# Summing the two rotated halves of q by accumulating DMAs instead of swap sends and a GpSimd addition, with new instruction orders

## The diff under test

The sends from SP, `q_swapped`, `qT` and the sum on POOL go. POOL waits until `q_turned` is written and issues two DMAs that add the sin plane of one half of the partitions onto the cos plane of the other half, in place. `attend` reads plane 0 of `q_turned` and waits for these DMAs. As `q_turned` is now read by `attend`, VectorE may write it again for group u only after the `attend` of group u-3 (before: after POOL's sum of u-3).

```diff
-            def swap_q(u):
-                s = u % 3
-                sp.wait_ge(q_turned_done, count(u))
-                sp.dma_start(q_swapped[0:P // 2, s], q_turned[P // 2:P, s, 1]).then_inc(q_swapped_in[s], 16)
-                sp.dma_start(q_swapped[P // 2:P, s], q_turned[0:P // 2, s, 1]).then_inc(q_swapped_in[s], 16)
...
             def add_q(u):
                 s = u % 3
-                pool.wait_ge(q_swapped_in[s], 32 * (u // 3 + 1))
-                if u >= 3:
-                    pool.wait_ge(num_filled, count_last(u, 3))
-                nc.gpsimd.tensor_tensor(qT[:, s], q_turned[:, s, 0], q_swapped[:, s], ALU.add).then_inc(qT_done, 1)
+                pool.wait_ge(q_turned_done, count(u))
+                nc.gpsimd.dma_start(q_turned[0:P // 2, s, 0], q_turned[P // 2:P, s, 1],
+                                    accum_op=ALU.add).then_inc(q_summed[s], 16)
+                nc.gpsimd.dma_start(q_turned[P // 2:P, s, 0], q_turned[0:P // 2, s, 1],
+                                    accum_op=ALU.add).then_inc(q_summed[s], 16)
...
             def turn_q_unit(u):
...
                 if u >= 3:
-                    dve.wait_ge(qT_done, count(u, 3))
+                    dve.wait_ge(num_filled, count_last(u, 3))
...
             def attend(u, j=None):
-                pe.wait_ge(qT_done, count(u))
+                pe.wait_ge(q_summed[u % 3], 32 * (u // 3 + 1))
                 pe.wait_ge(kvs_done, count(u))
                 for t in tiles_of(j):
-                    last = nc.tensor.matmul(p_num[:, t, 0:NW], qT[:, u % 3, t * P:(t + 1) * P],
+                    last = nc.tensor.matmul(p_num[:, t, 0:NW], q_turned[:, u % 3, 0, t * P:(t + 1) * P],
                                             kvs[:, u % 2, t // TPB], start=False, stop=(t % TPB == TPB - 1))
```

The list of calls of every engine is in a new order. Loads of x come earlier, `final_sum` on POOL comes later, with one more wait in `add_bias` (for `ob_done` of group u-2). Two stretches of the orders, POOL's at groups 3 to 6 and VectorE's at the end:

```diff
-            add_q(3)
             sum_outer(3)
+            pow2(2)
             add_k(4)
-            pow2(2)
             add_q(4)
             add_bias(1)
-            final_sum(1)
-            pow1(6)
+            add_q(5)
             sum_outer(4)
+            pow1(7)
             add_k(5)
+            final_sum(0)
             pow2(3)
             add_bias(2)
-            add_q(5)
-            final_sum(2)
-            pow1(7)
+            final_sum(1)
+            add_q(6)
...
+            invert(14)
+            divide(14)
+            mask_kv(15)
+            quantise_if_wide(12, is_small)
+            conv_tap(15, 0)
             add_lepe(14)
-            conv_tap(15, 0)
             gate(14)
             conv_tap(15, 1)
             conv_tap(15, 2)
-            quantise_if_wide(13, is_small)
             residual(14)
-            mask_kv(15)
+            invert(15, 0)
             stats2(14)
-            invert(15, 0)
             divide(15, 0)
             invert(15, 1)
+            quantise_if_wide(13, is_small)
             divide(15, 1)
```

On TensorE the last group is split as before, with `project_g` ahead of `transpose_t1`:

```diff
-            ffn(12, is_small, (v_done, count(15)))
-            attend(15, 0)
-            attend(15, 1)
+            attend(15, j=0)
+            project_g(15, (t2_done, count_last(14)), j=0)
+            attend(15, j=1)
+            project_g(15, (x2_done, count_last(14)), j=1)
             transpose_t1(15, (kvs_done, count(15)), j=0)
-            project_g(15, (t2_done, count_last(14)), j=0)
+            ffn(13, is_small, (yb_done, count(12)))
             transpose_t1(15, (q_turned_done, count(15)), j=1)
-            ffn(13, is_small, (yb_done, count(12)))
-            project_g(15, (x2_done, count_last(14)), j=1)
```

More of the change, by code:

```diff
@@ L196, in build @@
         q_turned_done = sem("q_turned_done")
-        q_swapped_in = [sem(f"q_swapped_in{n}") for n in range(3)]
+        q_summed = [sem(f"q_summed{n}") for n in range(3)]
         k_turned_done = sem("k_turned_done")
@@ L272, in turn_h2, with load_first_x @@
                              transpose=True).then_inc(h2T_in[s], 16)
-            for j in range(BPU):
+            def load_first_x(j):
                 half = slice(TPB * j, TPB * (j + 1))
                 sp.dma_start(xs[:, 0, half], x[0][:, half]).then_inc(x_first[j], 16)
+            load_first_x(0)
+            load_first_x(1)
+            load_x(1)
             sp.dma_start(ident[:], ident_c).then_inc(ident_in, 16)
             sp.dma_start(turn_k_narrow[:], turn_k_c).then_inc(turn_k_in, 16)
-            load_x(1)
@@ L307, in _ @@
[L307 to L312, removed]
             load_x(10)
             load_x(11)
+            store(0)
+            store(1)
+            turn_h2(5)
             load_x(12)
+            store(2)
             turn_h2(6)
+            store(3)
+            store(4)
             load_x(13)
+            turn_h2(7)
+            load_x(14)
+            turn_h2(8)
@@ L318, in _ @@
+            load_x(15)
             store(5)
-            swap_q(9)
-            turn_h2(7)
             store(6)
[L322 to L325, removed]
+            turn_h2(9)
+            turn_h2(10)
             store(7)
[L327 to L330, removed]
+            turn_h2(11)
+            turn_h2(12)
             store(8)
-            turn_h2(10)
-            swap_q(14)
-            turn_h2(11)
@@ L486, in _ @@
             var_eps1(1)
+            var_eps1(2)
             norm1(1)
+            var_eps1(3)
             move_v(0)
-            var_eps1(2)
             move_hT(1)
@@ L496, in _ @@
             move_hT(2)
+            norm1(3)
             conv_outer(1)
+            var_eps1(4)
             conv_middle(1)
-            norm1(3)
+            var_eps1(5)
+            move_hT(3)
             move_v(2)
-            move_hT(3)
-            var_eps1(4)
+            norm1(4)
+            norm1(5)
             var_eps2(0)
+            conv_outer(2)
             conv_middle(2)
-            conv_outer(2)
             norm2(0)
-            norm1(4)
             move_v(3)
+            move_hT(4)
+            conv_middle(3)
+            conv_outer(3)
             act.wait_ge(w_ready, 1)
@@ L526, in _ @@
             move_y(1)
[L527 to L537, removed]
+            norm1(6)
+            move_v(5)
+            norm2(2)
+            var_eps1(7)
+            move_hT(6)
@@ L538, in _ @@
+            conv_outer(5)
+            conv_middle(5)
+            var_eps2(3)
+            quantise_if_small(2, is_small)
+            norm1(7)
+            move_y(2)
             norm2(3)
+            move_hT(7)
             move_v(6)
-            var_eps1(7)
+            quantise_if_small(3, is_small)
             conv_middle(6)
+            var_eps1(8)
+            var_eps2(4)
             conv_outer(6)
-            quantise_if_small(3, is_small)
-            norm1(7)
-            var_eps2(4)
@@ L560, in _ @@
+            var_eps1(10)
+            move_hT(9)
             round_identity()
-            var_eps1(9)
+            move_y(5)
             conv_middle(8)
+            var_eps1(11)
+            var_eps2(6)
             conv_outer(8)
[L564 to L568, removed]
+            move_v(9)
             norm2(6)
-            move_v(9)
-            var_eps1(10)
+            norm1(10)
+            conv_outer(9)
@@ L572, in _ @@
             conv_middle(9)
-            conv_outer(9)
-            var_eps1(11)
             quantise_if_small(6, is_small)
-            norm1(10)
+            move_hT(10)
+            move_y(6)
             var_eps2(7)
-            move_y(6)
-            move_hT(10)
+            var_eps1(12)
+            move_v(10)
+            norm1(11)
             norm2(7)
[L581 to L584, removed]
+            move_hT(11)
+            norm1(12)
@@ L585, in _ @@
+            var_eps1(13)
+            quantise_if_small(7, is_small)
             conv_outer(10)
-            quantise_if_small(7, is_small)
-            var_eps1(13)
-            move_hT(11)
             var_eps2(8)
             move_y(7)
-            norm1(12)
+            conv_middle(10)
             move_v(11)
             norm2(8)
+            move_hT(12)
+            norm1(13)
+            quantise_if_small(8, is_small)
+            conv_middle(11)
             conv_outer(11)
-            move_hT(12)
@@ L777, in _ @@
             pow2(4)
-            add_q(6)
+            add_q(7)
+            pow1(8)
+            pow1(9)
+            sum_outer(6)
+            add_k(7)
+            pow2(5)
             add_bias(3)
-            pow1(8)
+            final_sum(2)
             final_sum(3)
[L782 to L786, removed]
-                add_q(t - 2)
-                final_sum(t - 5)
-                pow1(t)
-                sum_outer(t - 2)
+            sum_outer(7)
@@ L791, in _ @@
+            add_q(8)
+            add_k(8)
+            add_bias(4)
+            pow2(6)
+            pow1(10)
+            pow1(11)
+            final_sum(4)
+            sum_outer(8)
             add_k(9)
+            add_q(9)
             pow2(7)
-            pow1(11)
-            add_bias(6)
-            add_q(9)
+            add_q(10)
+            add_bias(5)
             pow1(12)
-            final_sum(6)
```

(292 more changed lines are left out.)

324 lines of the change are left out of this document (149 added, 175 removed).

## The program it belongs to

```python
x = x + attn(layernorm(x));  x = x + ffn(layernorm(x))
# attn, h = layernorm(x):
q = h @ Wq.T;  k = h @ Wk.T;  v = h @ Wv.T;  g = h @ Wg.T
q = q * cos + rotate_half(q) * sin;  k = k * cos + rotate_half(k) * sin
kv = einsum('bshd,bshe->bhde', k, v);  ksum = k.sum(axis=1);  vsum = v.sum(axis=1)
num = einsum('bshd,bhde->bshe', q, kv) * scale + vsum
den = einsum('bshd,bhd->bsh', q, ksum) * scale + seq_len
o = (num / den + conv5(v)) * g;  return o @ Wo.T
# ffn: y = (fp8(h2 / s_in) @ fp8(kernel / s_k)) * (s_in * s_k) + bias
```

## Baseline

| | before |
|---|---|
| median of three runs | 165.68 us (165.59 to 165.69) |
| span of the profiled execution, first to last instruction | 163.9 us |
| TensorE matmul busy | 151.8 us (93%) |
| VectorE busy | 147.5 us (90%) |
| POOL busy | 136.4 us (83%) |
| ScalarE busy | 125.6 us (77%) |
| share of 16 DMA engines, SP's queue | 33.5% |
| chain that ended last | PE 53%, DVE 25%, issue 11%, ACT 5%, POOL 3%, DMA 2% |

### Its profile

The page is one execution under the profiler, slowest core; times in us unless marked ns, Lnnn a source line. Parts: engine busy times, 40 slices in busy tenths (PEclk is TensorE's granted clock), DMA queues, the critical chain, the costliest instruction groups (busy, mean ns, idle before and its releaser), DMA issues.

```text
span 163.9 us, 3671 instructions
## 1 busy us (share of the span) xinstructions
PE 151.8 (93%) x1047; PEld 123.2 (75%) x1047; DVE 147.5 (90%) x275; ACT 125.6 (77%) x344; POOL 136.4 (83%) x164
## 2 busy tenths in 40 slices
PE   7899999999999999999999999999999999996830
PEld 2377789778878788887979777988888798875510
DVE  1378999999999999999999999999999989999814
ACT  4669581968898888889899798799576976666880
POOL 1467686968999798999999799989879969797991
PEclk9999999999999999999999999999999999999985
DMA  4912430040261527142741715452140402313305
GB/s 149 304 69 64 88 91 18 2 96 4 56 169 34 132 63 216 42 123 74 191 167 32 192 34 157 110 155 61 41 130 0 98 4 59 103 31 86 142 1 192
DMA packets 16390, 15.51 MB, mean 95 GB/s; under 512 B 8944, under 2 KB 10352, under 8 KB 16368
## 3 DMA queue, kind: packets, MB, share of 16 engines
q1 hardware_dynamic: 15936, 14.99, 33.5%
q10 hardware_dynamic: 432, 0.26, 0.5%
HBM read 5.02 MB, written 4.19 MB: 56 GB/s over the span
## 4 chain that ended last, share of the span: by engine, by line
PE 53%; DVE 25%; issue 11%; ACT 5%; POOL 3%; DMA 2%; DVEq 0%; ACTq 0%; POOLq 0%
DVE acc L985 7%; PE bank L1357 6%; PE bank L1301 6%; PE bank L1292 5%; PE bank L1319 5%; PE bank L1272 5%; PE bank L1281 5%; PE p_num L1330 5%; PE p_num L1338 5%; PE bank L1347 3%; PE bank L1309 3%; DVE st L948 3%; DVE x L1037 2%; DVE st L1047 2%; PE bank L1264 2%
## 5 line engine op out<-in xcount | busy, mean ns | idle before, releaser
L985 DVE SCALAR_TENSOR_TENSOR acc<-bank,columns,acc 128x510 f32<-128x510 f32 (+1 forms) x48 | 34.5, 719 | 0.4 <-ACT outer L408 0.2
L378 ACT ACTIVATE h<-xs,nmr,rs 128x128 f32<-128x128 f32 x64 | 26.3, 483 | 1.9 <-POOL nmr L669 1.8
L436 ACT ACTIVATE h<-x,nmr,rs 128x128 bf16<-128x128 f32 x60 | 24.7, 483 | 2.8 <-POOL nmr L680 2.2
L722 POOL TENSOR_TENSOR acc<-acc,outer 128x508 f32<-128x508 f32 x16 | 20.3, 1271 | 4.7 <-DVE acc L985 4.7
L666 POOL TENSOR_TENSOR rs<-ve,minus_half 128x4 f32<-128x4 f32 (+1 forms) x17 | 16.7, 979 | 6.8 <-ACT ve L369 6.8
L677 POOL TENSOR_TENSOR rs<-ve,minus_half 128x4 f32<-128x4 f32 (+1 forms) x17 | 16.6, 978 | 6.7 <-ACT ve L427 6.6
L970 DVE TENSOR_TENSOR k_turned<-bank,turn_k 128x1024 f32<-128x1024 f32 x16 | 19.5, 1218 | 2.3 <-PE bank L1281 2.1
L706 POOL TENSOR_TENSOR qT<-q_turned,q_swapped 128x512 f32<-128x512 f32 x16 | 20.4, 1277 | 0.6 <-DMA q_swapped<-q_turned 0.6
L713 POOL TENSOR_TENSOR k<-k_turned 128x512 f32<-128x512 f32 x16 | 20.4, 1274 | 0.5 <-DVE k_turned L970 0.5
L1319 PEld LDWEIGHTS bank<-v,k 128*128 128x128 f32 x128 | 16.6, 190 | 4.6 <-issue 4.1
L958 DVE TENSOR_TENSOR q_turned<-bank,turn_q 128x1024 f32<-128x1024 f32 x16 | 19.4, 1214 | 0.0
(11 more groups left out here) (78 smaller groups left out, 333.4 us busy)
## 6 DMA issues: line engine op xcount, KB each, us to landing
q_swapped<-q_turned SPq DMA_DIRECT2D x32, 128.0 KB, 2.4
xs<-in_x_dram SPq DMA_DIRECT2D x15, 256.0 KB, 3.5
out_dram<-ob SPq DMA_DIRECT2D x15, 256.0 KB, 2.3
xs<-in_x_dram SPq DMA_DIRECT2D x2, 128.0 KB, 2.8
turn_q<-in_turn_q_dram SPq DMA_DIRECT2D x1, 256.0 KB, 3.8
out_dram<-ob SPq DMA_DIRECT2D x2, 128.0 KB, 1.7
h2T<-h SPq DMA_TRANSPOSE x14, 2.4
w_qk<-in_w_qk_dram ACTq DMA_DIRECT2D x1, 128.0 KB, 2.9
```

The source lines that it names most:

```text
L378: last = nc.scalar.activation(h[:, s, t], xs[:, u % NX, t], ACT.Identity, scale=rs1[:, s, t:t + 1], bias=nmr1[:, s, t:t + 1])
L436: last = nc.scalar.activation(h2[:, s3, t], x2[:, u % 4, t], ACT.Identity, scale=rs2[:, s, t:t + 1], bias=nmr2[:, s, t:t + 1])
L985: nc.vector.scalar_tensor_tensor(out=part, in0=p_vT[:, :, lo + off:hi + off], scalar=conv_w[:, k:k + 1], in1=part, op0=ALU.mult, op1=ALU.a ...
```

## Timing with the edit

The kernel now needs 2.2% more time.

The changed kernel takes 169.22 us (168.97 to 169.38), the one before 165.63 us beside it. The ratio is 1.0221 with a 95% interval of 1.0209 to 1.0234: 2.2% slower, where 0.7% faster had been forecast.

A forecast was written before the change was run, and what follows sets the result against it. TensorE and VectorE together were taken to bound the kernel in steady state. From 165.68 us, 0.8 off the tail, 0.3 off the start and nothing in the middle gave 164.6 us, range 162.6 to 169.5.

The forecast's parts named there:

- TensorE and VectorE hold the middle and relief of POOL gives nothing there: Steady state, 40 to 80 us: TensorE busy 39.74 and VectorE 39.64 of 40 us, so some tenths to gain at most.
- the two issues cost POOL 0.94 us, as on SP, and its load falls: POOL, each group: two DMA issues at SP's 0.47 us replace a 1.28 us sum; load falls from 8.3 to 8.0 us.
- the rival way: POOL, each group: issues at 0.98 us each, 9.0 us needed, 9.2 with waits, kernel about 170 us; chance of slower 0.37.
- the new lists call the sum early, so a landing of 3 to 4 us is covered: TensorE's wait before attend: the sum is called further ahead, so a DMA landing of 3 to 4 us is hidden.
- the middle gives and loses nothing: Steady-state middle: products and VectorE operations of a group stay as they are, so a change of nothing was taken.
- the tail gives 0.8 us and the start 0.3: Both ends: 0.8 us saved in the tail, with the last group's kv mask and inversion earlier, and 0.3 at the start.

## Review

### Why the prediction was wrong

**The outcome and its main cause.** The change made the kernel 2.2% slower, 169.22 us against 165.63. The main cause is the new orders of the engines' lists: with all work for the sum of q taken out of both kernels, the new orders took 167.93 us and the old ones 165.84, so 2.1 to 2.3 of the 3.6 us are theirs alone. The rest, 1.3 us, is what POOL's time for the DMA issues, 1.79 us a group, costs in these orders. With no DMAs and a POOL addition of 1.80 us in their place the kernel took 169.60 us, all of the loss and a little more. The orders have a part in this too. A POOL addition of 1.28 us, as long as the one that was replaced, took the new orders from 167.93 to 168.90 us, while leaving that work out of the old orders gained nothing. So holding POOL for longer than the old addition did is worth only 0.3 to 0.7 us.

**That TensorE and VectorE hold the middle and relief of POOL gives nothing there: right.** In the kernel before, TensorE was busy 99.53 of the 100 us from 40 to 140. With the sum and the sends left out of the old orders the time did not move (ratio 1.0001, 0.9986 to 1.0015), though POOL had some 14 us less to do in that stretch. So in those orders taking the sum off POOL had nothing to win.

**That the two issues cost POOL 0.94 us, as on SP, and its load falls: wrong, by almost a factor of two.** SP's 0.47 us for an issue is no guide to POOL's (and SP's second send of a group took 0.60). POOL's busy time rose from 136.4 to 144.7 us although 20.4 us of additions had gone, which is 1.79 us a pair. The Trainium skill, DMA: Bandwidth & Descriptors, section "SWDGE vs HWDGE vs iDMA", says that for DMAs issued from GpSimd its own cores compute the descriptors in software. The trace fits that, as POOL shows 0.9 and 1.1 us for the two issues of a group and its next instruction is longer too. The Trainium skill, DMA: Bandwidth & Descriptors, section "Anatomy of one DMA — SWDGE (gpsimd) path", calls descriptor generation a small, variable part of a DMA's fixed cost. Here an issue held POOL for 0.90 us, and a pair for longer than the addition that it was to save. The measurement decides, though no run shows how much of the 0.90 us is descriptor generation.

**That an issue might cost POOL 0.98 us, so that it needs 9.0 us a group and the kernel takes 170 us (the rival way): the price was near, most of the path to the time was wrong.** The issues cost 0.90 us each. That this is near 0.98 is chance: it was taken from POOL's power operation, with which an issue shares nothing that a row shows, and 0.98 is the mean of two shapes (1.02 and 0.70 us) and not the smallest. And 1.79 us of POOL's time a group, put into the old orders without any DMA, cost 1.2 us and not 4: ratio 1.0069 (1.0052 to 1.0085). Between 40 and 140 us POOL then was busy 96.7 of 100 us, and TensorE still 99.5. POOL came near its limit and did not become the bound. The measured time lies close to the 170 us of this way by luck, as the larger part of it came from the orders.

**That the new lists call the sum early, so a landing of 3 to 4 us is covered: right, and it had a price that was left out.** The DMAs landed after 3.2 us in the median, and no wait of TensorE for them is left. How much the early calls are worth shows when they are missing: with the accumulating DMAs in the old orders, attend waited 8.2 us for them in sum, up to 3.69 at once, and the kernel took 181.78 us. So the new orders win back 12.6 us against that, and this is why they were needed. The forecast took them as free.

**That the middle gives and loses nothing: this is the step that failed.** It rested on the engines' loads, and not on where each call stands. In the middle TensorE got through 697 products instead of 714, which at 0.14 us each is 2.4 of the 3.6 us. It stood for 2.8 of 100 us instead of 0.5, and 2.5 of these in front of the fp8 products, which wait for the norm of h2, a transposing DMA and the quantisation. Over the whole run these waits were 5.0 us, 0.4 before. Without any sum of q they were still 4.3 us, and TensorE stood for 2.1 us in the middle: so the larger part comes with the orders and not with the DMAs. With five of these products one entry later in TensorE's list, and nothing else changed, the kernel took 167.70 us instead of 169.22 and these waits fell to 2.2 us. That places 1.5 us. Part of the lateness is in the transposing DMA itself: in the new orders without any sum of q the quantisation waited 3.6 us for it and the slowest landed after 4.4 us, against 0.9 us and 2.5 us in the old orders. Why it lands later there, and what the rest of the orders costs, was not taken apart.

**That the tail gives 0.8 us and the start 0.3: wrong.** From the start of the last group's attend to the end are 14.4 us before (149.50 to 163.9) and 15.2 after (152.15 to 167.3). The last-but-one group's fp8 products wait 1.68 us for their quantised input in the tail, where they waited 0.44. At the start, the table of q's angles is loaded behind more of x. It was issued at 5.91 us instead of 3.10 and landed at 10.85, and the first turn of q began at 10.95 instead of 10.3 us. By 40 us TensorE had done 230 products instead of 232, so the start cost some 0.3 us.

**The traffic.** With the new orders and the same bytes sent by plain DMAs from SP the kernel took 168.12 us, with no transfers of q 167.93, and the intervals of the ratios overlap. So plain traffic is not a cause. The accumulating DMAs are heavier: beside them the transposing DMA of h2 landed after 2.8 us in the median, with plain sends or none after 2.4. Accumulating DMAs without POOL's time were not tried. But POOL's time alone already gives the whole loss, so little is left for them.

### What to carry to other kernels

Here POOL was 92% busy beside two engines at 98 to 99%, and it was not the bound. Before finding another home for an engine's work, leave that work out altogether and see whether the time moves; here it moved by nothing. Price a DMA issue by the engine that issues it, and look at the instruction behind it as well. When a change needs new orders, cost the orders as a change of their own: run them once with the disputed work left out, and look in the waits for the engine that sets the pace.

### What the runs showed of the hardware

An accumulating DMA of 128 KB within SBUF, half the partitions onto the other half, landed 3.2 us after its issue in the median and 5.6 at most; plain sends of the same size from SP took 2.3 to 2.4. The Trainium skill, DMA: Bandwidth & Descriptors, section "Anatomy of one DMA — SWDGE (gpsimd) path", gives 2.0 us plus bytes over 436 GB/s for a DMA issued from GpSimd. By that an estimate for 128 KB is 2.3 us. The accumulating ones, which go this way, took 0.9 us more.

For the same 4.20 MB the accumulating DMAs kept the 16 DMA engines busy for half as long again as plain sends, 16.7% of the span against 11.1%. Other transfers landed later beside them: the stores of the result after 2.9 us in the median instead of 2.3, and the transposing DMA after 2.8 instead of 2.4, both in the same orders and beside plain sends or none.

TensorE's clock made the late landing dearer. In the old orders with accumulating DMAs TensorE was busy 0.86 of the 4 us from 48 to 52, and the granted clock then was one half (1.2 GHz) from 52 to 56 us:

```profile
48.00:52.00 4.00, 0.86 (x4) 0.86 (x5) 1.12 (x3) 1.51 (x5) 3.90 (x6) 0.76 0.60 163
52.00:54.00 2.00, 2.00 (x11) 2.00 (x11) 0.61 (x3) 0.00 (x0) 0.82 (x1) 0.50 0.69 104
54.00:56.00 2.00, 2.00 (x7) 0.77 (x6) 1.76 (x3) 0.84 (x4) 0.00 (x0) 0.50 0.17 27
```

The eight products of attend took 2.18 us there, and 1.17 at 63.28 in the same trace. So the wait of 3.69 us in one piece cost more than its own length. After the change the four waits in the middle, 2.5 us in sum and none over 0.85, left the clock at 1.00.
